# First head group's scores as float32 products straight from the projections, in the opening of an attention and expert kernel

## The edit

Group 0 now takes heads 0, 2, 4 and 6 (group 1 the odd ones), whose 16 rows begin at partitions 0, 32, 64 and 96 of the first projection. ScalarE writes the first queries and keys as float32 only, the queries in two halves; the selectors and `sk`, `sq` are gone. The 16 units of group 0 are scored as float32 products of 16 rows, two heads at a time by turns (units 0, 1 are one query tile of heads 0 and 1). Five float32 products of the identity with itself stand at the head of each of steps 3 to 10. GpSimd makes the parts of the first projections for group 1, and VectorE prepares the mask tiles 0 to 3. The ring of score tiles grows from 13 to 15.

```diff
-WARM = {"start": 15}
-START = [(-15, "xT", 0, "act", 4), (-15, "xT", 1, "act", 5), (-13, "k", 0, "act", 3), (-11, "q", 0, "act", 6),
-         (-10, "sk", 0, "act", 3), (-9, "sk", 1, "act", 4), (-8, "q", 1, "dve", 0), (-7, "sq", 0, "act", 5),
-         (-6, "sq", 1, "act", 6)]
-START_LATER = [(4, "k", 1, "dve"), (6, "v", 0, "dve"), (8, "v", 1, "dve"), (11, "v", 2, "dve"), (14, "v", 3, "dve")]
+WARM = {"start": 15, "first group": 5}
+START = [(-15, "xT", 0, "act", 4), (-15, "xT", 1, "act", 5), (-13, "k", 0, "act", 3), (-11, "q", 0, "act", 6)]
+START_LATER = [(1, "q", 1, "dve"), (3, "k", 1, "dve"), (5, "v", 0, "dve"), (7, "v", 1, "dve"), (9, "v", 2, "dve"), (11, "v", 3, "dve")]
-SP_RING = 13
+SP_RING = 15
+        first_qk = [t[0][:, 0:2, :].rearrange("p a s -> p (a s)").bitcast(F32) for t in (qs, ks)]
+        def head(g, j):
+            return 8 * (g // 2) + g % 2 + 2 * j
+        def unit(h, qt):
+            return 8 * (h // 2) + 2 * qt + h % 2 if h < 4 else 4 * h + qt
...
# gpsimd, s == -1
-                    for qt in range(2):
-                        build_am(0, qt)
-                    for k in range(2, 4):
+                    for k in (1, 0, 2, 3):
                         split(0, k)
# scalar, empty(j)
-                    act.activation(parts[n][:, 0, :], m[:, :], ACT.Identity, bias=bias, scale=scale).then_inc(s_high0, 1)
-                    i = act.activation(q32[n][:, :], m[:, :], ACT.Identity, bias=bias, scale=scale)
+                    for at in range(0, S, S if n else S // 2):
+                        i = act.activation(first_qk[n][:, at:at + (S if n else S // 2)], m[:, at:at + (S if n else S // 2)],
+                                           ACT.Identity, bias=bias, scale=scale)
+                        if n == 0 and at == 0:
+                            i.then_inc(s_q0, 1)
# vector
-                if s == -11:
-                    first_low_parts("k")
-                if s == -9:
-                    first_low_parts("q")
-                    first_am(2)
+                if s in (-11, -10, -9):
+                    first_am(s + 11)
-                if s == 3:
+                if s == 2:
                     first_am(3)
# tensor, score(u)
+                if G == 0:
+                    h, qt = head_of(u), tile_of(u)
+                    if u == 0:
+                        wait_job(pe, "k", 0, 0)
+                        pe.wait_ge(s_q0, 1)
+                    if u == QT:
+                        wait_job(pe, "q", 0, 0)
+                    if u % 2 == 0 and u:
+                        pe.wait_ge(s_added, u - 1)
+                    pe.matmul(ps_s[u % 3][:, :], first_qk[0][32 * h:32 * h + DH, P * qt:P * qt + P], first_qk[1][32 * h:32 * h + DH, :],
+                              start=True, stop=True).then_inc(s_score, 1)
+                    return
             def scores_until(u):
+                if 0 <= u < 14:
+                    u = u // 2 * 2 + (3 if u >= 6 else 1)
# tensor, transposes(s)
-                    pe.wait_ge(s_exp, 4 * h + 4)
+                    pe.wait_ge(s_exp, unit(h, QT - 1) + 1)
# tensor, the loop over steps
+                if s == 3:
+                    wait_job(pe, "q", 0, 0)
+                if 3 <= s <= 10:
+                    keep_warm(WARM["first group"], ps_u)
                 scores_until(s)
...
-                        scores_until(s + ahead * (s >= 0))
+                        scores_until(s + ahead * (s >= 12))
                         fill(j, s)
```

More of the change, by code:

```diff
@@ L33 @@
 Q_PART = [0, 0, 0, 1, 1, 2]
-K_PART = [0, 1, 2, 0, 1, 0]
 PAIR_RUNS = [(0, 3), (3, 5), (5, 6)]
@@ L44 @@
 BY_VECTOR = (1, 3, 6, 8, 12, 14)
-WARM = {"start": 15}
-BY_TENSOR = 2
-START = [(-15, "xT", 0, "act", 4), (-15, "xT", 1, "act", 5), (-13, "k", 0, "act", 3), (-11, "q", 0, "act", 6),
-         (-10, "sk", 0, "act", 3), (-9, "sk", 1, "act", 4), (-8, "q", 1, "dve", 0), (-7, "sq", 0, "act", 5),
-         (-6, "sq", 1, "act", 6)]
-START_LATER = [(4, "k", 1, "dve"), (6, "v", 0, "dve"), (8, "v", 1, "dve"), (11, "v", 2, "dve"), (14, "v", 3, "dve")]
+WARM = {"start": 15, "first group": 5}
+START = [(-15, "xT", 0, "act", 4), (-15, "xT", 1, "act", 5), (-13, "k", 0, "act", 3), (-11, "q", 0, "act", 6)]
+START_LATER = [(1, "q", 1, "dve"), (3, "k", 1, "dve"), (5, "v", 0, "dve"), (7, "v", 1, "dve"), (9, "v", 2, "dve"), (11, "v", 3, "dve")]
 PROJECTIONS = [6, 8, 12, 15, 39, 42, 55, 57, 60, 63]
@@ L209, in build @@
         am = [am0, sb("am1", [P, QT, S], F32, att)]
-        qs = [sb(f"qs{i}", [96, 4, S], BF16, att) for i in range(QK_RING)]
-        ks = [sb(f"ks{i}", [96, 4, S], BF16, att) for i in range(QK_RING)]
+        qs = [sb(f"qs{i}", [P if i == 0 else 96, 4, S], BF16, att) for i in range(QK_RING)]
+        ks = [sb(f"ks{i}", [P if i == 0 else 96, 4, S], BF16, att) for i in range(QK_RING)]
+        first_qk = [t[0][:, 0:2, :].rearrange("p a s -> p (a s)").bitcast(F32) for t in (qs, ks)]
         va = [va0, sb("va1", [P, QT, H, 32], F32, att)]
@@ L406, in build @@
         s_am0 = sem("first_am_by_vector")
-        s_sel = sem("selectors_ready")
         s_bqk = sem("qk_bias_in")
@@ L423, in build @@
         s_bqs = sem("scaled_query_bias")
-        s_high0 = sem("first_high_parts_ready")
-        s_parts0 = sem("first_low_parts_ready")
+        s_q0 = sem("first_queries_ready")
         s_parts = sem("parts_ready")
@@ L493, in parts_made, with head_of, tile_of @@
         def parts_made(eng, n):
-            eng.wait_ge(*((s_parts0, 4 - 2 * n) if n < 2 else (s_parts, n - 1)))
+            eng.wait_ge(s_parts, (2, 1)[n] if n < 2 else n + 1)
+        def head(g, j):
+            return 8 * (g // 2) + g % 2 + 2 * j
+        def unit(h, qt):
+            return 8 * (h // 2) + 2 * qt + h % 2 if h < 4 else 4 * h + qt
+        def head_of(u):
+            return 2 * (u // 8) + u % 2 if u < 16 else u // 4
+        def tile_of(u):
+            return u % 8 // 2 if u < 16 else u % 4
         def mask_place(b, qt):
@@ L503, in mask_place @@
             return mk[n % 2], s_mask[n % 2], 16 * (n // 2 + 1)
-        selectors = [t[:, :].bitcast(BF16)[:, 0:3 * BY_TENSOR * 6 * DH].rearrange("p (k h c d) -> p k h c d", k=3, h=BY_TENSOR, d=DH)
-                     for t in (sp[SP_RING - 4], sp[SP_RING - 3])]
         def bank(j):
@@ L533, in load_mask @@
                 if b:
-                    sp.wait_ge(s_am, QT * b + qt - 3)
+                    n = QT * b + qt - 2
+                    sp.wait_ge(*((s_am0, n - 1) if n < 4 else (s_am, n - 3)))
                 to, signal, _ = mask_place(b, qt)
@@ L552, in load_qk @@
                     sp.wait_ge(s_score, 16 * (G - QK_RING + 1))
-                lo_h = 0 if G else BY_TENSOR
-                sp.dma_start(qs[G % QK_RING][:, lo_h:4, :], q_d[b, 4 * g + lo_h:4 * g + 4].rearrange("h k d t -> (k d) h t")).then_inc(s_qkin[G % QK_RING], 16)
+                heads = slice(head(g, 0), head(g, 3) + 1, 2)
+                sp.dma_start(qs[G % QK_RING][0:96, :, :], q_d[b, heads].rearrange("h k d t -> (k d) h t")).then_inc(s_qkin[G % QK_RING], 16)
                 for lo, hi in PAIR_RUNS:
-                    src = k_d[b, 4 * g + lo_h:4 * g + 4, 0:hi - lo].rearrange("h k d t -> (k d) h t")
-                    sp.dma_start(ks[G % QK_RING][DH * lo:DH * hi, lo_h:4, :], src).then_inc(s_qkin[G % QK_RING], 16)
+                    src = k_d[b, heads, 0:hi - lo].rearrange("h k d t -> (k d) h t")
+                    sp.dma_start(ks[G % QK_RING][DH * lo:DH * hi, :, :], src).then_inc(s_qkin[G % QK_RING], 16)
             for i in range(2):
@@ L584, in _ @@
                     store_parts(0, 0)
-                    for G in range(2):
-                        load_qk(G)
+                    load_qk(1)
                     load_adj(1)
@@ L662, in _ @@
             pool.memset(gate[:, :, E:32], 0.0).then_inc(s_setup, 1)
[L663 to L672, removed]
             for i in range(2):
@@ L689, in split @@
                     pool.wait_ge(s_stored[n % 2], 16 * STORES[n % 2] * (n // 2))
-                if n in (2, 3):
-                    wait_job(pool, ("sq", "sk")[n % 2], 0, BY_TENSOR - 1)
                 q, p = q32[n % 2], parts[n % 2]
-                link(pool.tensor_copy(p[:, 0, :], q[:, :]))
-                link(pool.tensor_tensor(q[:, :], q[:, :], p[:, 0, :], ALU.subtract))
+                whole = first_qk[n] if n < 2 else q
+                link(pool.tensor_copy(p[:, 0, :], whole[:, :]))
+                link(pool.tensor_tensor(q[:, :], whole[:, :], p[:, 0, :], ALU.subtract))
                 link(pool.tensor_copy(p[:, 1, :], q[:, :]))
@@ L701, in build_am @@
                 pool.wait_ge(signal, count)
-                if b == 0:
-                    pool.wait_ge(s_adj0[qt], 16)
-                elif qt == 0:
+                if qt == 0:
                     pool.wait_ge(s_adj, 16 * b)
@@ L838, in empty @@
                     i = act.activation(xlnT[:, j.i, :], m[:, :], ACT.Copy)
-                if j.kind in ("sk", "sq"):
```

(35 more changed lines are left out.)

## What the kernel has to compute

```python
# 4 batches, S = 512, D = 256, H = 16 heads of 16
Q, K, V = heads(layernorm(x), Wq, bq), heads(ctx, Wk, bk), heads(ctx, Wv, bv)
scores = einsum('bhqd,bhkd->bhqk', Q, K) / sqrt(16) + adj
scores = where(mask == 0, -inf, scores)
x = x + einsum('bhqk,bhkd->bhqd', softmax(scores), V) @ Wo.T + bo
x = x + experts(layernorm(x)) + shared(layernorm(x))
```

## The kernel as it stood

| | |
|---|---|
| median of 3 runs | 742.64 us (741.16 to 743.73) |
| the profiled execution | 741.64 us, its span 739.6 us |
| TensorE matmul, weight load | 704.5 us (95%), 565.4 us (76%) |
| VectorE, ScalarE, GpSimd | 600.8 us (81%), 491.2 us (66%), 241.9 us (33%) |
| adding the mask, VectorE L997 | 256 times, mean 685 ns |
| exponential, ScalarE L823 | 256 times, mean 723 ns |
| chain of waits, shares | TensorE 73%, VectorE 12%, ScalarE 6% |

### Profiler output for the unedited kernel

How to read it: one execution, slowest core, us unless ns; L and a number is a source line. 1 busy time by engine, 2 the same in 40 slices (tenths; PEclk the granted TensorE clock), 3 DMA queues, 4 the chain that set the end, 5 groups by cost and what they waited for, 6 DMA issues and landing times.

```text
span 739.6 us, 14847 instructions
## 1 busy us (share of the span) xinstructions
PE 704.5 (95%) x5234; PEld 565.4 (76%) x5234; DVE 600.8 (81%) x1432; ACT 491.2 (66%) x828; POOL 241.9 (33%) x235
## 2 busy tenths in 40 slices
PE   7789999999999999998899998999999999999994
PEld 5455665656665666665677788999999999999994
DVE  4888998899789898985789729888888888888752
ACT  3688898878887898893421126666666666666641
POOL 7429607270445500024101211333333333333322
PEclk9999999999999999999999999999999999999997
DMA  7683555242452314000600147777777767777522
GB/s 259 193 227 107 150 157 133 76 132 55 138 147 65 76 41 129 30 1 1 199 30 1 44 167 221 208 204 204 205 204 207 202 200 199 199 200 204 166 43 28
DMA packets 78380, 100.80 MB, mean 136 GB/s; under 512 B 5744, under 2 KB 55280, under 8 KB 78320
## 3 DMA queue, kind: packets, MB, share of 16 engines
q1 hardware_dynamic: 72176, 91.65, 41.6%
q0 software_dynamic: 6144, 8.39, 6.5%
HBM read 82.20 MB, written 17.83 MB: 135 GB/s over the span
## 4 chain that ended last, share of the span: by engine, by line
PE 73%; DVE 12%; ACT 6%; issue 5%; POOL 1%; DMA 1%; SPq 1%; DVEq 0%; POOLq 0%; ACTq 0%
PE ps_t L1352 8%; PE ps_t L1442 7%; PE ps_t L1444 7%; PE ps_t L1443 7%; PE ps_u L1363 6%; PE ps_s L1335 5%; PE ps_s L1557 4%; PE ps_s L1556 4%; PE ps_s L1558 4%; ACT sp L823 3%; PE ps_m L1352 3%; PE ps_u L1444 2%; PE ps_u L1442 2%; PE ps_u L1443 2%; DVE sp L997 2%
## 5 line engine op out<-in xcount | busy, mean ns | idle before, releaser
L823 ACT ACTIVATE sp<-sp,mn 128x512 f32<-128x512 f32 x256 | 181.5, 723 | 40.1 <-DVE mn L997 39.3
L997 DVE CUSTOM_DVE_ANT_0 sp<-ps_s,am 128x512 f32<-128x512 f32 x256 | 172.0, 685 | 26.8 <-PE ps_s L1335 26.0
L1352 PEld LDWEIGHTS ps_t<-ident,sp 128*128 128x128 f32 x776 | 91.9, 141 | 54.6 <-issue 20.7
L1352 PE MATMUL ps_t<-ident,sp 128*128 128x128 f32 x776 | 117.8, 276 | 2.9 <-DVE pt L1005 1.1
L1442 PE MATMUL ps_t<-x_hi,w_hi 128*128 128x256 f32 x384 | 111.4, 290 | 0.8 <-DVE x L1105 0.5
L1444 PE MATMUL ps_t<-x_hi,w_lo 128*128 128x256 f32 x384 | 108.9, 284 | 0.0
L1443 PE MATMUL ps_t<-x_lo,w_hi 128*128 128x256 f32 x384 | 108.9, 284 | 0.0
L794 POOL DMA_INDIRECT xg<-xn_rows,idx x32 | 40.4, 1262 | 208.0 <-DVE wt L1265 203.1
L1335 PE MATMUL ps_s<-ks,qs 96*128 96x512 bf16 x256 | 97.4, 382 | 3.7 <-DMA ks<-k_parts 1.9
L963 ACT ACTIVATE gl<-ps_t 128x256 f32<-128x256 f32 x96 | 36.9, 384 | 78.1 <-PE ps_t L1444 77.1
L368 DVE TENSOR_TENSOR w_lo<-raw,w_hi 128x1024 fp32r<-128x1024 f32 x64 | 77.9, 1218 | 0.0
(11 more groups left out here) (260 smaller groups left out, 1545.9 us busy)
## 6 DMA issues: line engine op xcount, KB each, us to landing
raw<-in_WgT SPq DMA_DIRECT2D x32, 512.0 KB, 3.8
raw<-in_WuT SPq DMA_DIRECT2D x32, 512.0 KB, 3.8
wd<-in_WdT SPq DMA_DIRECT2D x32, 512.0 KB, 4.3
q_stacks<-parts SPq DMA_DIRECT2D x48, 128.0 KB
qs<-q_stacks SPq DMA_DIRECT2D x15, 384.0 KB, 4.5
mk<-in_mask SPq DMA_DIRECT2D x14, 256.0 KB, 5.8
k_parts<-parts SPq DMA_DIRECT2D x24, 128.0 KB
am<-in_adj SPq DMA_DIRECT2D x3, 1024.0 KB, 7.5
```

Of the source, the lines that this page charges most:

```text
L823: act.activation(sp[u % SP_RING][:, :], sp[u % SP_RING][:, :], ACT.Exp, bias=mn[:, u % SP_RING:u % SP_RING + 1], scale=-1.0).then_inc(s_ex ...
L997: dve.tensor_tensor_reduce(sp[u % SP_RING][:, :], ps_s[u % 3][:, :], am[b % 2][:, qt, :], 1.0, LARGEST, ALU.add, ALU.min, mn[:, u % SP_RIN ...
L1352: i = pe.transpose(turn_bank[s][:, P * qt:P * qt + P], sp[(4 * h + qt) % SP_RING][:, P * kt:P * kt + P], ident[:, :])
```

## Measured

New time over old: 1.0095, so slower.

The changed kernel takes 748.78 us (median of 4 runs, 748.16 to 749.69) against 741.9 us of the kernel before beside it: ratio 1.0095, 95% interval 1.0063 to 1.0126, so about 7 us slower. The profiled execution took 748.16 us, its span 746.4 us (739.6 before).

The account below looks back on a forecast made before the run. The opening, up to group 0's first value product, was taken to bound the kernel: 32 us of TensorE work from 14.4 reaches 46.4 without waits; VectorE's work after about 38 puts it near 49, giving 745.2 us, range 739.5 to 751.

Parts of the forecast that it names:

- the first value product, not the first score, at the centre: Opening: a shift of group 0's first value product, at 46.23 us before, is carried to the end.
- the float32 pairs overlap: Group 0's scores: row groups overlap like column groups, sixteen units 7.6 us; if not, about 6 us more, near 751.
- the identity products stand on the path: Steps 3 to 10: five identity products, ten passes, add 1.1 us a step to TensorE's work.
- VectorE's work follows behind them: After steps 3 to 10: nine mask additions of 0.69 us, the copies and the norm keep VectorE busy.
- busy all the time from 50 us on: TensorE runs without a gap from 50 us on, so the opening counts only until then.
- 2.6 us at the first value product: End of the opening: first value product expected near 49 us, about 2.6 us later than before.
- The pair of scores: Group 0's float32 scores on TensorE: about 0.95 us a pair if row groups overlap.
- The identity products were put at 8.8 us: TensorE in steps 3 to 10: 1.1 us a step, 8.8 us in eight steps.
- the two early projections: TensorE work in the opening: two projections cost 3.4 us.
- about 38: Steps 3 to 10 alone hold TensorE until about 38 us.
- some 10 us of VectorE's work: Between about 38 us and the first value product: VectorE stays busy some 10 us more.
- The other side that it named: Identity products fill TensorE's waits, over half the early start survives: 739.5 us; faster by over 0.3% had chance 0.22.

## Review

### Why the prediction was right in its direction and short in size

**The main cause.** TensorE's own work, in its written order, sets the opening of the changed kernel. Between the first score and the first value product it got forty identity products, 9.29 us of the chain of waits, and float32 pairs of scores (the products of two heads, side by side), 1.06 us each and 8.5 for eight. The first scores came 6.2 us earlier (13.79 for 20.00 us) and the first value product 5.69 us later (51.92 for 46.23); from there to 110 us TensorE has hardly a gap, and the first expert product still stood 5.7 us later. The whole kernel was 7 us slower (ratio 1.0095).

**How much of it is the identity products.** Put alone into the kernel before they moved its first value product by 4.1 us and made it slower, ratio 1.0060 (1.0044 to 1.0077). Taken out of the changed kernel, they gave back 3.2 us of the 9.29 there and 4.9 us of the whole time, and it was still slower than the kernel before (1.0025, 1.0004 to 1.0046). They can't be had for nothing either way: without them the granted clock went to its lower level, 1.2 GHz, and a pair took 2.07 us for 1.13. With them left out and products of 32 rows in place of 16, which kept the clock up through those steps, the first value product came 4.1 us earlier than in the changed kernel (47.85). Both runs put some 4.1 of the 5.69 us on the identity products.

**What the forecast had right.** It forecast 745.2 us, slower than before, and gave slower a chance of 0.50. It put the first value product, not the first score, at the centre; it forecast that the float32 pairs overlap, that the identity products stand on the path, and that VectorE's work follows behind them; 748.78 us lies in its range of 739.5 to 751. It took TensorE for busy all the time from 50 us on, from a row that ends at 60; in the kernel before TensorE is busy 220.56 of the 224 us from 120 to 344 and 95.59 of the 106 behind them, and the delay was carried over these too.

**Where it was short.** It gave 2.6 us at the first value product, and 5.69 came. Three terms of its sum were too small. The pair of scores was put at 0.95 us, taken from eight passes in four column groups: it took 1.06. The identity products were put at 8.8 us and took 9.29, and the two early projections at 3.4, where they took 3.8. A wait of 0.79 us before a pair stood in no term. So steps 3 to 10 ended at 39.7 us and not at "about 38", though the first scores came at 13.8 and not at 14.4. And the rest from there to the first value product was put at some 10 us of VectorE's work, 11 by its "near 49": it took 12.2 (39.74 to 51.92). In it TensorE waited 1.59 us at step 15 and 0.76 us at step 20. The first of these goes with the order of the units: with two heads by turns, the third head's transposes need the exponential of unit 14, done at 45.26, where head by head they need that of unit 11, done at 41.2. That is read from the code and the trace; no run puts the order back. The 1.1 us that came up among the experts were in no term. In that trace the granted clock was 0.92 in the 30 us where it was 0.98 before, and in the other traces the experts took from 0.1 to 1.4 us longer than before, so they are not shown to be the change's.

**The other side that it named.** It said the identity products might fall into time in which TensorE would wait anyway. In the kernel before about half of them did. In the changed kernel there was little such time: with products of 32 rows and no identity products TensorE waited only 2.1 us for additions in the opening, and with the identity products one gap of 0.79 us was left in those steps. With TensorE full, VectorE and ScalarE were busy 5.34 and 3.39 of the 10 us from 30 to 40, and were 9.61 and 7.32 before.

**What was not in the forecast at all.** Even without the identity products and with the clock at its upper level up to 40.8 us (32 rows a product, which sum a neighbouring head in and so give other scores), the first value product was at 47.85 us, 1.6 later than before. VectorE stood 3.43 us for a reciprocal root of the norm that GpSimd made behind the parts of the projections, and TensorE 4.04 us behind it. With the root made first it was at 46.09 us and no difference from the kernel before is shown (1.0012, 0.9995 to 1.0029), with VectorE busy 9.89 of 10 us from 30 to 40. So behind TensorE stood GpSimd's order, and behind that VectorE. Whether the early start has anything left to give stays open. In that run five operations of VectorE on the norm took some 2.1 us longer in all beside GpSimd's parts than without them, and after TensorE's wait of 2.06 us the clock stood at its lower level from about 39.1 to 42.5 us, worth up to 1.7 us of TensorE's time (an estimate, half of the 3.4); no run takes either away.

**The clock.** The run without identity products and the one with 32 rows and the root made first had the same gaps on TensorE up to 25 us and the same busy time from 14 to 24 us, 8.94 of 10. With products of 16 rows the granted clock fell to the lower level, 1.2 GHz, from about 24.4 to 34.6 us (0.84 granted from 23 to 25, 0.50 from 25 to 33, 0.60 from 33 to 35); with 32 rows, and with 64, it stayed at 1.00 from 20 to 34 us. What TensorE did before the fall differs in the rows, and in the values that they hold, alone. In the runs of 32 and 64 rows it fell only behind a wait of TensorE of 2.06 to 4.23 us, at the engine's next work or up to 0.5 us into it; in the changed kernel, behind a wait of 1.59 us, it did not. The Trainium skill, page "TensorE: Matmul & The Clock Gate", section "What's actually happening", says that the clock is set by how busy TensorE has been of late. Read as busy time in the profile, that does not part these two runs, and the measurement decides. Each of these is one traced execution: the clock fell in two with 16 rows and none or two identity products a step, and in these steps in none of three with 32 or 64 rows. The mean clock of whole executions overlaps, 0.979 to 0.991 with 16 rows and no identity products and 0.987 to 0.993 with 32 or 64, so how often it falls is not shown.

### What to carry to other kernels

An early start counts only at the first instruction behind which the bottleneck has no gap; sum up what stands in the engine's written order between the two before moving work forward. Products that only keep the clock up stand in the engine's order like any other work, and what of them does not fall into idle time delays all behind them (4.1 us for forty of them in the kernel before): look at what they hold up, and price the clock that falls without them, before choosing their number: here two a step or none gave the same time (ratios 1.0026 and 1.0025), five a longer one (1.0095). When a wait is taken away, read the next engine's list in order as well: a small result made late behind large work can hold all that comes after it.

### What the runs showed of the hardware

- Two float32 products of 16 rows, at different partitions and so in different rows of the array, ran side by side: four passes of 512 columns in 1.06 us of the chain of waits (1.13 in the timeline, from the first start to the last end), where four passes of 128 rows in a projection take 1.72.
- In the trace without identity products the granted clock fell to 0.50 after a stretch of such 16-row pairs, although TensorE was busy 8.94 of the 10 us from 14 to 24; with 32 or 64 rows it stayed at 1.00 until TensorE had stood for 2 us and more. The pair itself took 1.13 us with 16, 32 and 64 rows while the clock was up, and 2.07 with 16 at the lower level.
- Work of GpSimd beside VectorE slowed VectorE: with the parts moved under the norm, an operation of the norm on 128x4 took 1.01 us that takes 0.16 alone, and one on 128x256 0.76 for 0.41. The Trainium skill, page "SBUF — State Buffer", section "SBUF: two separate sides", says that the two share a pair of ports, and that of a GpSimd operation and a VectorE operation with two inputs in SBUF the one that starts first holds it for its whole instruction, while the other waits. The trace agrees: VectorE's operation of 1.01 us, with two such inputs, began at 33.46 and ended at 34.47, and GpSimd's subtraction of 1.17 us, begun at 33.29, ended at 34.46.
